# Graph network, middle layers: the node tile is added by GpSimd behind its gathers instead of by VectorE

## The chip, the cores and the metric

The kernel runs on 1 core of one Trainium2 chip. The metric is the device time of one execution in microseconds (us); less is better. The core has five engines that run their own instruction streams and meet at semaphores: TensorE (PE in the rows), VectorE (DVE), ScalarE (ACT), GpSimd (POOL) and SyncE (SP). GpSimd also issues the indirect DMAs (gathers and scatters), SyncE issues most plain DMAs.

## The reference, cut to what matters

A graph of 100,000 nodes with 64 features and 25,000 edges goes through one small graph layer and then through five layers of this form. The change touches the second part.

```python
h = jnp.maximum(_layernorm(x), 0.0)
y = h                                      # x of _L1_gnn_ref
for l in range(5):
    n = _leaky(y @ W1[l] + b1[l]) @ W2[l] + b2[l]
    e = _leaky(edge_attr @ We1[l] + be1[l]) @ We2[l] + be2[l]
    msg = n[src] * e * dot_scale[l]
    agg = jax.ops.segment_sum(msg, dst, num_segments=N)
    out = y + agg * res_w[l]
    y = _layernorm(out) * ln_g[l] + ln_b[l]
return x + y
```

Only nodes that are the target of some edge see `agg`. For every other node the five layers are a chain of five layer norms on one row, and that chain is what the text calls the node work: for a row of the node tile it computes a result `y` and then writes `x + y` to the output.

## The kernel before, in words

**Stages.** The last stage of the program, `layers`, handles the five layers, numbered 0 to 4. In each layer the edges are cut into 25 bodies (`BODIES`) of 1024 edges, and each body of layers 0 to 3 also carries one tile of the node work: 125 partitions x 8 rows x 64 features, fp32. Layer 0 is `first`, layers 1 to 3 are one hardware loop (`middle`) and layer 4 is `last`; layer 4 has no node work. Layers 1 to 3 are called the middle layers here.

**Order.** Each engine has a hand-written list of steps, and each entry is a pair of a distance and a step: `(4, idx)` in a round c works on body c + 4. A round of an engine goes through its list from left to right. `staged` writes the rounds out, four to a turn of a loop. `b.now`, `b.prev` and `b.oldest` are the semaphore values for body b, for body b - 1 and for body b - 4. The last two bodies of a layer (23 and 24) follow separate lists, `closing`.

**Names of a middle layer.**
- `ST` is the edge state: four buffers (`b.w`) of 128 partitions x 16 rows x 64. Rows 8 to 15 are a plain load. Rows 0 to 7 are loaded as well, and are then overwritten by gathers.
- SP: `load_state` (L1528) loads `ST` of body c + 4 and counts `st_in`. Ahead of it in the same round stand `load_ea` (L1507) and `load_nodes` (L1532), which loads `XN`, the node tile, of body c + 4. Behind it stand `store_state` (L1548) and `store_nodes` (L1552), both of body c. The loads of bodies 0 to 3 of a layer are issued at the end of the layer before (L1520).
- POOL: `idx` (L1583) copies eight columns of indices for body c + 4, and `look` (L1592) issues the 8 gathers of body c + 3 once `st_in` of that body has come.
- PE: `turn_src` (L1628) waits for the gathers (`looked`) of body c + 2 and transposes them. `n_final` (L1722) makes the node result of body c in PSUM; it stands ahead of `turn_src` in the round.
- DVE: `n_out` (L2012) scales that result from PSUM into `ON` (two buffers) and counts `sn["out"]`. `n_add` (L2017) adds `XN` to `ON` in place and counts `sn["row"]`.

Two waits on `sn["row"]` matter: `store_nodes` of body c waits for body c's count, and `load_nodes` of body c + 4 waits for body c's count too (`b.oldest`), since it overwrites `XN` of body c. SP issues in order, so whatever stands behind `load_nodes` in its round waits with it:

```python
[(4, load_ea), (4, load_nodes), (4, load_state), (1, load_ahead), (0, store_state), (0, store_nodes)],
```

Of the kernel before, what the change touches and what calls it, by code (L numbers as in the profile page):

```python
# [6 lines left out]
ALU = mybir.AluOpType  # L7
# [16 lines left out]
BODIES = -(-E // BE)  # L24
# [11 lines left out]
CP = 125  # L36
# [116 lines left out]
def wait_apart(eng, passed, *waits):  # L153


    for semaphore, value in waits:
        eng.wait_ge(semaphore, value)
    eng.sem_inc(passed, 1)
# [1223 lines left out]
def layers(nc, v):  # L1382
# [5 lines left out]
    x1_d, st_d, st_rows, xd_d, e_d, out = (v[k] for k in ("x1_d", "st_d", "st_rows", "xd_d", "e_d", "out"))  # L1388
# [4 lines left out]
    S2 = 2 * ET  # L1393
    PAIRS = NB // 2
    TERMS = 1 + LEN[STEPS]
    with semaphores(nc, "ly_", clear=False) as sem, ExitStack() as ctx:
        def sb(name, shape, dt=fp32):
            return ctx.enter_context(nc.sbuf_tensor("ly_" + name, shape, dt))
# [18 lines left out]
        XN = sb("XN", [CP, 4, NB, F])  # L1417
# [14 lines left out]
        ON = sb("ON", [P, 2, NB, F])  # L1432
# [19 lines left out]
        sn = {k: sem("n_" + k) for k in node_sems}  # L1452
# [34 lines left out]
        def all_layers(eng, begin, first, middle, last, tails=(None, None)):  # L1487

            staged(eng, BODIES, *first, layer=0, tail=tails[0])
            with fetched(eng, 1, L - 1, long=True) as l:  # L1490
                begin(l)
                staged(eng, BODIES, *middle, layer=l, tail=tails[1])
            begin(L - 1)
            staged(eng, BODIES, *last, layer=L - 1)
# [71 lines left out]
        @block.gpsimd  # L1566
        def _(pool):
            def first_idx(b):
                pool.wait_ge(s0["ready"], b.oldest)
                nc.gpsimd.tensor_copy(gi[:, b.w, 0:ET], srci[:, bass.ds(b.i * ET, ET)])  # L1570
                nc.gpsimd.tensor_copy(gi[:, b.w, ET:], dsti[:, bass.ds(b.i * ET, ET)]).then_inc(s["idx"], 1)

            def gather_x1(b):

                wait_apart(pool, passed, (s["idx"], b.now), (xd_out[b.w], b.in4()), (rows_clear, b.w + 1))
                for k in range(S2):
                    pool.indirect_dma_start(out=X1[:, b.w, k, :], out_offset=None, in_=x1_d,  # L1577
                                            in_offset=bass.IndirectOffsetOnAxis(ap=gi[:, b.w, k:k + 1], axis=0),
                                            bounds_check=N - 1, oob_is_err=False).then_inc(x1_in[b.w], 16)

            def idx(b):
                pool.wait_ge(s["src_turned"], b.prev if isinstance(b.i, int) and b.i == 0 else b.oldest)
                nc.gpsimd.tensor_copy(gi[:, b.w, 0:ET], pidx[:, bass.ds((b.layer + 1) % 2, 1), bass.ds(b.i * ET, ET)].rearrange("p o k -> p (o k)")).then_inc(s["idx"], 1)  # L1583

            def look(b):


                stored = [(st_out[u], b.value(("layer stored", u), b.layer * (16 * ((BODIES + 1 - u) // 2)) + 16)) for u in (0, 1)]
                wait_apart(pool, passed, (s["idx"], b.now), (st_in[b.w], b.in4(skip=1)),
                           *(stored if isinstance(b.i, int) and b.i == 0 else ()))  # L1590
                for k in range(ET):
                    pool.indirect_dma_start(out=ST[:, b.w, k, :], out_offset=None, in_=st_rows,  # L1592
                                            in_offset=bass.IndirectOffsetOnAxis(ap=gi[:, b.w, k:k + 1], axis=0),
                                            bounds_check=2 * ROWS - 1, oob_is_err=False).then_inc(looked[b.w], 16)

            def last_idx(b):
                if isinstance(b.i, int) and b.i == 0:
                    for u in (0, 1):
                        pool.wait_ge(on_out[u], 16 * (L - 1) * ((BODIES + 1 - u) // 2) + 16)
                pool.wait_ge(sl["gone"], b.at(4, L - 1))  # L1600
                nc.gpsimd.tensor_copy(li[:, b.w, :], lasti[:, bass.ds(b.i * ET, ET)]).then_inc(sl["idx"], 1)

            def scatter(b):
                wait_apart(pool, passed, (sl["idx"], b.at(0, L - 1)), (sl["final"], b.at(0, L - 1)))
                for k in range(ET):
                    pool.indirect_dma_start(out=out, out_offset=bass.IndirectOffsetOnAxis(ap=li[:, b.w, k:k + 1], axis=0),  # L1606
                                            in_=XD[:, b.u, k, :], in_offset=None,
                                            bounds_check=N - 1, oob_is_err=False).then_inc(scattered[b.u], 16)

            def scattered_all(b):  # L1610
                pool.wait_ge(scattered[b.u], b.in2(ET, skip=L - 1))
                pool.sem_inc(sl["gone"], 1)

            def begin(l):
                pool.wait_ge(weights, 1)

            all_layers(pool, begin, [(4, first_idx), (3, gather_x1)],
                       [(4, idx), (3, look)],
                       [(4, idx), (1, last_idx), (0, scatter), (3, look), (0, scattered_all)])

        @block.tensor
# [247 lines left out]
        def _(dve):  # L1869
# [72 lines left out]
            def norm(G):  # L1942
                def step(b):
                    moments(t1, s, b, G, P, t1["var"][:, 0:G])
                return step

            def norm_shifts(done, G):
                def step(b):
                    dve.wait_ge(*done(b))
                    shifts(t1, s, b, G)  # L1950
                return step
# [30 lines left out]
            def n_red(q):  # L1982
                def step(b):
                    dve.wait_ge(sn[f"sq{q}"], b.now)
                    nc.vector.tensor_reduce(WT[:, b.u, 2 * q:2 * q + 2, :, 0], SQ[:, q % 2].rearrange("p a (l f) -> p a l f", f=F),  # L1985
                                            AX.X, ALU.add).then_inc(sn[f"red{q}"], 1)
                return step

            def n_v(q):
                def step(b):  # L1990
                    if q == 0:
                        for k in range(PAIRS):
                            dve.wait_ge(sn[f"red{k}"], b.now)
                        dve.wait_ge(sn[f"ln{L - 1}"], b.prev)
                        nc.vector.scalar_tensor_tensor(RV[:], NV[:, b.w, :], EPS, WT[:, b.u, :, 0, 0], ALU.mult, ALU.add).then_inc(sn["v0"], 1)
                        return
                    n, at = LEN[q], SLOT[q]
                    dve.wait_ge(sn["cf"], b.now)
                    dve.wait_ge(sn[f"s{q - 1}"], b.now)
                    nc.vector.tensor_tensor(SV[:, :, at:at + q + 1], SS[:, b.w, :, 0:q + 1], SS[:, b.w, :, q:q + 1].to_broadcast([CP, NB, q + 1]),  # L2000
                                            ALU.mult).then_inc(sn[f"m{q}"], 1)
                    dve.wait_ge(sn[f"m{q}"], b.now)
                    nc.vector.tensor_tensor(WT[:, b.u, :, q, 1:1 + n], SV[:, :, 0:n], CF[:, b.u, :, BASE[q]:BASE[q] + n], ALU.mult).then_inc(sn[f"w{q}"], 1)  # L2003
                    dve.wait_ge(sn[f"w{q}"], b.now)
                    nc.vector.tensor_reduce(RV[:], WT[:, b.u, :, q, 0:1 + n], AX.X, ALU.add).then_inc(sn[f"v{q}"], 1)
                return step
# [7 lines left out]

            def n_add(b):
                dve.wait_ge(sn["out"], b.now)
                nc.vector.tensor_tensor(ON[0:CP, b.u], ON[0:CP, b.u], XN[:, b.w], ALU.add).then_inc(sn["row"], 1)  # L2017

            def begin(l):
# [10 lines left out]

            def order(enter_, entered_):
                return ([(1, n_v(0)), (1, msg), (1, n_cf)] + enter_ + [(1, scan), (1, n_v(1)), (1, join), (1, add_sums)] + entered_ +
                        [(0, n_out), (1, stats_src), (0, n_add), (1, stats_dst), (1, n_v(2)), (1, norm(S2)), (2, n_red(0)),
                         (1, norm_shifts(lambda b: (s["src_done"], b.prev), S2)), (1, n_v(3)), (3, n_stats), (2, n_red(1)), (3, n_moments),
                         (1, n_v(4)), (2, n_red(2)), (3, n_centre), (2, n_red(3))])

# [4 lines left out]

            closing = [(1, msg), (1, scan), (1, join), (1, add_sums), (1, stats_src), (1, stats_dst), (1, norm(S2)),
                       (1, norm_shifts(lambda b: (s["src_done"], b.prev), S2)), (0, n_out), (0, n_add), (1, n_v(0)), (1, n_cf),
                       (1, n_v(1)), (1, n_v(2)), (1, n_v(3)), (1, n_v(4)), (1, n_out), (1, n_add)]

# [30 lines left out]
```

## Time and profile before

| | us |
|---|---|
| median of 3 runs | 3665.11 |
| lowest and highest of the runs | 3663.23, 3669.7 |
| the profiled execution, its own time | 3664.03 |
| span of its instructions | 3662.4 |
| VectorE busy in the span | 2473.5 |
| TensorE matmuls busy | 2464.5 |
| GpSimd busy | 2046.9 |
| ScalarE busy | 2001.7 |

In the trace the three middle layers lie at about 1770 to 3095 us from the span's start, some 440 us each. The profile gives busy time by engine, instructions in order of time, what ended an engine's idle time ahead of an instruction (in square brackets), and how long a transfer took from issue to landing. "issue" as a releaser means that no other engine or transfer is seen to have released the instruction. Durations of GpSimd are rough.

### The profile page before, as it was taken

How to read it: one execution, taken by the hardware profiler on the slowest of the kernel's cores; microseconds unless marked ns; L12 is line 12 of the kernel's file. 1: busy time of each engine (PE TensorE's matmuls, PEld its weight loads, DVE VectorE, ACT ScalarE, POOL GpSimd, SP SyncE). 2: the span in 40 equal slices, each digit the busy share in tenths (PEclk: the TensorE clock that was granted, in tenths of full speed). 3: DMA queues.
4: the chain of work that ended last, by engine and by line, in shares of the span. 5: the costliest groups of instructions: out<-in, count | busy, mean ns of one | idle time of the engine just before them, and what ended most of it. 6: DMA issues, size and time to landing. Idle time of an engine off the chain costs nothing.

```text
span 3662.4 us, 56175 instructions
## 1 busy us (share of the span) xinstructions
PE 2464.5 (67%) x11786; PEld 1315.8 (36%) x11786; DVE 2473.5 (68%) x9881; ACT 2001.7 (55%) x5224; POOL 2046.9 (56%) x1992
## 2 busy tenths in 40 slices
PE   3777877848997466666577775777667786444333
PEld 2444444423443233333344443444334443111111
DVE  3666666647776477888599985989769996322322
ACT  0222223215665488888478884788758876222222
POOL 3777777750000777776355534555355553677776
PEclk9988888879998688889799997999879997555555
DMA  7654555527775233333233332333323333111210
GB/s 280 202 123 117 142 122 120 139 55 244 254 253 183 60 120 117 116 119 122 94 123 112 115 120 67 122 120 106 112 77 120 121 108 104 65 58 59 70 50 23
DMA packets 283888, 442.61 MB, mean 121 GB/s; under 512 B 111769, under 2 KB 122365, under 8 KB 281600
## 3 DMA queue, kind: packets, MB, share of 16 engines
q1 hardware_dynamic: 189636, 370.86, 30.4%
q0 software_dynamic: 80000, 36.56, 6.6%
q10 hardware_dynamic: 14096, 33.75, 2.4%
q14 instruction: 137, 1.12, 0.1%
q8 instruction: 19, 0.31, 0.0%
HBM read 267.98 MB, written 198.94 MB: 127 GB/s over the span
## 4 chain that ended last, share of the span: by engine, by line
DVE 22%; PE 16%; ACT 15%; issue 9%; POOL 3%; DMA 2%; DVEq 0%; ACTq 0%; POOLq 0%; SPq 0%
DVE ly_WT L1985 6%; ACT ly_NS L1805 4%; ACT ly_NS L1797 3%; DVE ly_t_st L1939 3%; PE banks L1647 3%; PE banks L1722 2%; DVE ly_tn_st L1967 2%; ACT ly_ST L1784 2%; PE banks L1720 2%; PE bank L1677 2%; POOL ly_ST L1592 2%; DVE ly_WT L2003 2%; PE banks L1654 1%; DMA ly_ST<-st_d,ly_gi 1%; PE banks L1628 1%
## 5 line engine op out<-in xcount | busy, mean ns | idle before, releaser
L1592 POOL DMA_INDIRECT ly_ST<-st_d,ly_gi x800 | 861.0, 1076 | 705.2 <-issue 307.3
L1577 POOL DMA_INDIRECT ly_X<-x_d,ly_gi x400 | 412.9, 1032 | 122.3 <-issue 122.3
L862 POOL DMA_INDIRECT agg_d<-fs_sums,fs_addi x200 | 329.7, 1649 | 158.3 <-issue 89.2
L1985 DVE TENSOR_REDUCE ly_WT<-ly_SQ 125x10 f32<-125x640 f32 x400 | 325.0, 813 | 80.3 <-ACT ly_SQ L1826 80.2
L1647 PE MATMUL banks<-ly_XT,wcur 64*128 64x512 f32 x500 | 178.1, 796 | 227.2 <-ACT ly_XDT L1762 227.0
L1700 PE MATMUL banks<-rhs,ly_TT 64*125 64x320 f32 x1600 | 324.2, 508 | 0.0
L1939 DVE BATCH_NORM_STATS2 ly_t_st<-bank 128x6 f32<-128x64 f32 x1000 | 143.5, 217 | 218.0 <-PE bank L1677 217.4
L1826 ACT ACTIVATE ly_SQ<-banks 125x640 f32<-125x640 f32 x400 | 276.4, 692 | 22.3 <-PE banks L1700 18.9
L1628 PE MATMUL banks<-ident,ly_ST 128*128 128x128 f32 x500 | 102.8, 343 | 240.7 <-DMA ly_ST<-st_d,ly_gi 236.6
L874 POOL DMA_INDIRECT fs_G<-in_x_dram,natd x200 | 211.8, 1059 | 80.9 <-issue 57.0
L1797 ACT ACTIVATE ly_NS<-bank,ly_t_nb,ly_t_rs 128x64 f32<-128x64 f32 x800 | 248.1, 443 | 0.0
L1805 ACT ACTIVATE ly_NS<-bank,ly_t_nb,ly_t_rs 128x64 f32<-128x64 f32 x800 | 245.2, 406 | 1.5 <-DVE ly_t_nb L1892 1.5
L1606 POOL DMA_INDIRECT out_dram<-ly_XD,ly_li x200 | 195.8, 979 | 76.2 <-issue 68.7
L1720 PE MATMUL banks<-wrow,ly_SST 48*125 48x512 f32 x200 | 128.2, 725 | 124.7 <-ACT ly_SST L1849 124.5
L1570 POOL COPY ly_gi<-srci 128x8 int32 (+1 forms) x25 | 5.3, 211 | 362.0 <-SPq L1499 362.0
L1908 DVE SCALAR_TENSOR_TENSOR ly_MSG<-banks,wcur,ly_E 128x512 f32<-128x512 f32 x125 | 93.8, 750 | 164.4 <-PE banks L1656 163.7
L1654 PE MATMUL banks<-ly_XT,wcur 128*128 128x512 f32 x250 | 177.1, 797 | 41.2 <-ACT ly_HB L1767 34.2
L1700 PEld LDWEIGHTS banks<-rhs,ly_TT 64*125 64x125 f32 x1600 | 153.8, 206 | 116.7 <-issue 96.7
L1757 ACT ACTIVATE ly_XT<-banks,wcur 128x512 f32<-128x512 f32 x25 | 19.4, 777 | 311.7 <-PE banks L1628 311.7
L1188 PE MATMUL bank<-eat,wall 64*128 64x512 f32 x150 | 106.7, 799 | 121.8 <-ACT fs_E L916 121.8
L1767 ACT ACTIVATE ly_HB<-banks,wcur 128x1024 f32<-128x1024 f32 x125 | 139.2, 1113 | 81.6 <-PE banks L1647 81.6
L1628 PEld LDWEIGHTS banks<-ident,ly_ST 128*128 128x128 f32 x500 | 78.0, 180 | 280.2 <-DMA ly_ST<-st_d,ly_gi 272.5
(347 smaller groups left out, 6503.2 us busy)
## 6 DMA issues: line engine op xcount, KB each, us to landing
ly_ST<-st_d SPq DMA_DIRECT2D x100, 512.0 KB, 5.6
st_d<-ly_NS SPq DMA_DIRECT2D x75, 512.0 KB, 6.1
e_d<-fs_E SPq DMA_DIRECT2D x125, 256.0 KB
ly_E<-e_d SPq DMA_DIRECT2D x125, 256.0 KB, 7.8
st_d<-ly_NS SPq DMA_DIRECT2D x25, 1024.0 KB, 7.2
agg_d<-flags ACTq DMA_DIRECT2D x16, 1566.5 KB, 32.3
ly_XN<-x_d SPq DMA_DIRECT2D x100, 250.0 KB
out_dram<-ly_ON SPq DMA_DIRECT2D x100, 250.0 KB
```

Source lines behind the costliest of these rows:

```text
L862: pool.indirect_dma_start(out=agg_d, out_offset=bass.IndirectOffsetOnAxis(ap=addi[:, i % 2, h:h + 1], axis=0), in_=sums[:, i % 2, h, :], i ...
L1577: pool.indirect_dma_start(out=X1[:, b.w, k, :], out_offset=None, in_=x1_d, in_offset=bass.IndirectOffsetOnAxis(ap=gi[:, b.w, k:k + 1], axi ...
L1592: pool.indirect_dma_start(out=ST[:, b.w, k, :], out_offset=None, in_=st_rows, in_offset=bass.IndirectOffsetOnAxis(ap=gi[:, b.w, k:k + 1], ...
L1628: last = nc.tensor.transpose(IN[:, k * P:(k + 1) * P], ST[:, b.w, 2 * k:2 * k + 2, :].rearrange("p a f -> p (a f)"), ident[:])
L1647: last = nc.tensor.matmul(PS2[:, a * GRP:(a + 1) * GRP], wcur[a * F:(a + 1) * F, W1_C:W1_C + HID], XT[a * F:(a + 1) * F, b.u, :], start=Tr ...
L1654: nc.tensor.matmul(MLP[:], wcur[:, SH_C:SH_C + HID], XT[:, b.u, :], start=True, stop=False, skip_group_check=True)
L1700: last = nc.tensor.matmul(NODES[q % 2][0:CP, a * GRP:a * GRP + LEAD], TT[a * F:(a + 1) * F, b.w, q * CP:(q + 1) * CP], rhs[a * F:(a + 1) * ...
L1797: last = nc.scalar.activation(NS[:, b.u, ET + g, :], BACK_DST[:, g * F:(g + 1) * F], ACT.Identity, bias=t1["nb"][:, g:g + 1], scale=t1["rs ...
L1805: last = nc.scalar.activation(NS[:, b.u, g, :], BACK_SRC[:, g * F:(g + 1) * F], ACT.Identity, bias=t1["nb"][:, ET + g:ET + g + 1], scale=t ...
L1826: nc.scalar.activation(SQ[:, q % 2], NODES[q % 2][0:CP, :].rearrange("p (a c) -> p a c", a=2)[:, :, 0:LEAD], ACT.Square).then_inc(sn[f"sq{ ...
L1939: last = nc.vector.bn_stats(t1["st"][:, g, :], BACK_DST[:, g * F:(g + 1) * F])
L1985: nc.vector.tensor_reduce(WT[:, b.u, 2 * q:2 * q + 2, :, 0], SQ[:, q % 2].rearrange("p a (l f) -> p a l f", f=F), AX.X, ALU.add).then_inc( ...
```

## The change

In layers 1 to 3, for bodies 0 to 22 of each, `n_add` is taken out of the list of VectorE, and a new step `add_nodes` with the same operands and the same count stands at the end of the list of GpSimd, behind `idx` of body c + 4 and `look` of body c + 3. It waits for the count of the body before (`sn["row"]`) and for `n_out` of its own body. Bodies 23 and 24, and layer 0, keep the add on VectorE, with one more wait on the count of the body before, which may now come from GpSimd. That is 69 additions moved (3 layers x 23 bodies).

```diff
+            def add_nodes(b):
+                if isinstance(b.i, int) and b.i >= BODIES - 2:
+                    return
+                pool.wait_ge(sn["row"], b.prev)
+                pool.wait_ge(sn["out"], b.now)
+                nc.gpsimd.tensor_tensor(ON[0:CP, b.u], ON[0:CP, b.u], XN[:, b.w], ALU.add).then_inc(sn["row"], 1)
...
             all_layers(pool, begin, [(4, first_idx), (3, gather_x1)],
-                       [(4, idx), (3, look)],
+                       [(4, idx), (3, look), (0, add_nodes)],
...
             def n_add(b):
                 dve.wait_ge(sn["out"], b.now)
+                dve.wait_ge(sn["row"], b.prev)
                 nc.vector.tensor_tensor(ON[0:CP, b.u], ON[0:CP, b.u], XN[:, b.w], ALU.add).then_inc(sn["row"], 1)
...
             def order(enter_, entered_):
...
-                        [(0, n_out), (1, stats_src), (0, n_add), (1, stats_dst), (1, n_v(2)), (1, norm(S2)), (2, n_red(0)),
+                        [(0, n_out), (1, stats_src), (1, stats_dst), (1, n_v(2)), (1, norm(S2)), (2, n_red(0)),
```

The instruction list of GpSimd at a round of the middle layers' loop, as a difference (minus before, plus changed): L1592 is the 8 gathers of body c + 3, L1582 and L1583 are `idx` of the next round.

```order
@@ -310,4 +313,7 @@
 L157 ISA
 L1592 DMA ly_ST<-st_d,ly_gi 128x64 x8
+L1599 ISA
+L1600 REGISTER_ALU
+L1601 TENSOR_TENSOR ly_ON<-ly_ON,ly_XN 125x512
 L1582 ISA
 L1583 ISA
```

The add stands behind all 8 gathers of its round and ahead of the next round's index copy; nothing else of GpSimd's list moved in the loop.

The instruction list of VectorE at the same place, before (L2012 is `n_out`, L1934 and L1939 are the statistics of the two halves of the edge state, L2017 is `n_add`):

```order
L2012 TENSOR_TENSOR ly_ON<-banks,ly_AL 125x512
L1934 BN_STATS ly_t_st<-bank 128x6 x8
L2017 TENSOR_TENSOR ly_ON<-ly_ON,ly_XN 125x512
L1939 BN_STATS ly_t_st<-bank 128x6 x8
L2000 TENSOR_TENSOR ly_SV<-ly_SS 125x8x3
```

And in the changed kernel, where the line numbers are 7 higher:

```order
L2019 TENSOR_TENSOR ly_ON<-banks,ly_AL 125x512
L1941 BN_STATS ly_t_st<-bank 128x6 x8
L1946 BN_STATS ly_t_st<-bank 128x6 x8
L2007 TENSOR_TENSOR ly_SV<-ly_SS 125x8x3
L2010 TENSOR_TENSOR ly_WT<-ly_SV,ly_CF 125x8x5
```

The add is gone between the two groups of statistics.

SyncE's list is the same in both kernels. At a round it reads (L1527 and L1546 are waits of the state's load and store):

```order
L1532 DMA ly_XN<-x_d 125x512
L1527 ISA x2
L1528 ISA
L1528 REGISTER_ALU
L1528 DMA ly_ST<-st_d 128x1024
L1546 ISA
L1548 ISA
L1548 DMA st_d<-ly_NS 128x1024
L1552 ISA
L1552 DMA out_dram<-ly_ON 125x512
```

The state's load stands behind the load of the node tile, whose wait is for the add's count; what sets that count has moved, the list has not.

## Rows read from the trace of the kernel before

**Rows 1.** Busy time and count by engine, TensorE clock, DMA share, 2300 to 2600 us.

```profile
core 0: us, PE busy (x) PEld busy (x) DVE busy (x) ACT busy (x) POOL busy (x), PEclk, DMA share, GB/s
2300.00:2600.00 300.00, 236.40 (x1208) 139.45 (x1208) 272.16 (x1106) 240.82 (x708) 163.55 (x166) 0.93 0.37 117
```

**Rows 2.** Timeline of GpSimd, one round: start, duration, instruction, idle time before it.

```profile
2440.20 1.03 POOL L1592 DMA_INDIRECT ly_ST<-st_d,ly_gi  x1 [5.39 <-issue]
2441.54 1.00 POOL L1592 DMA_INDIRECT ly_ST<-st_d,ly_gi  x1 [0.31 <-issue]
...
2449.80 1.00 POOL L1592 DMA_INDIRECT ly_ST<-st_d,ly_gi  x1 [0.30 <-issue]
2450.81 0.20 POOL L1583 COPY ly_gi<-pidx 128x8 int32 x1
2455.86 1.02 POOL L1592 DMA_INDIRECT ly_ST<-st_d,ly_gi  x1 [4.84 <-DMA ly_ST<-st_d]
```

**Rows 3.** Timeline of VectorE, the same round: `n_out` and `n_add`.

```profile
2445.97 0.69 DVE L2012 TENSOR_TENSOR ly_ON<-banks,ly_AL 125x512 f32<-125x512 f32 x1
...
2447.95 0.67 DVE L2017 TENSOR_TENSOR ly_ON<-ly_ON,ly_XN 125x512 f32<-125x512 f32 x1
```

**Rows 4.** Timeline of SyncE's queue, the same round and part of the next.

```profile
2448.80 0.31 SPq L1532 DMA_DIRECT2D ly_XN<-x_d  x1
2449.38 0.34 SPq L1528 DMA_DIRECT2D ly_ST<-st_d  x1
2450.17 0.36 SPq L1548 DMA_DIRECT2D st_d<-ly_NS  x1
2450.80 0.31 SPq L1552 DMA_DIRECT2D out_dram<-ly_ON  x1
2451.88 0.38 SPq L1507 DMA_DIRECT2D ly_E<-e_d  x1
2465.11 0.31 SPq L1532 DMA_DIRECT2D ly_XN<-x_d  x1
2466.01 0.35 SPq L1528 DMA_DIRECT2D ly_ST<-st_d  x1
```

**Rows 5.** Timeline of GpSimd, first gathers of bodies 4 and 24, layers 1 to 3.

```profile
1839.52 1.03 POOL L1592 DMA_INDIRECT ly_ST<-st_d,ly_gi  x1 [22.10 <-DMA ly_ST<-st_d]
...
2159.91 1.02 POOL L1592 DMA_INDIRECT ly_ST<-st_d,ly_gi  x1 [5.58 <-DMA ly_ST<-st_d]
...
2278.50 1.03 POOL L1592 DMA_INDIRECT ly_ST<-st_d,ly_gi  x1 [24.37 <-DMA ly_ST<-st_d]
...
2600.32 1.00 POOL L1592 DMA_INDIRECT ly_ST<-st_d,ly_gi  x1 [4.25 <-DMA ly_ST<-st_d]
...
2718.18 1.06 POOL L1592 DMA_INDIRECT ly_ST<-st_d,ly_gi  x1 [23.75 <-DMA ly_ST<-st_d]
...
3041.73 1.00 POOL L1592 DMA_INDIRECT ly_ST<-st_d,ly_gi  x1 [3.60 <-DMA ly_ST<-st_d]
```

**Rows 6.** Timeline of TensorE, `turn_src` of body 24 in layers 1 to 3.

```profile
2184.05 1.06 PE L1628 MATMUL banks<-ident,ly_ST 128*128 128x128 f32 x4
...
2623.72 0.60 PE L1628 MATMUL banks<-ident,ly_ST 128*128 128x128 f32 x4
...
3066.05 0.71 PE L1628 MATMUL banks<-ident,ly_ST 128*128 128x128 f32 x4
```

**Rows 7.** Timeline at body 0 of layer 2, with GpSimd idle: VectorE, then SyncE.

```profile
2268.53 0.69 DVE L2012 TENSOR_TENSOR ly_ON<-banks,ly_AL 125x512 f32<-125x512 f32 x1 [1.91 <-PE banks L1722]
...
2270.24 0.68 DVE L2017 TENSOR_TENSOR ly_ON<-ly_ON,ly_XN 125x512 f32<-125x512 f32 x1
...
2271.95 0.37 SPq L1528 DMA_DIRECT2D ly_ST<-st_d  x1
```

**Rows 8.** Source view of the gathers and of `turn_src`: first and last start; landing time.

```profile
L1592 POOL DMA_INDIRECT ly_ST<-st_d,ly_gi x800: 998/1004/2006, 1774.7 to 3612.1; - x160
...
DMA to landing us min/median/max: 2.2/2.5/8.3
...
L1628 PE MATMUL banks<-ident,ly_ST x500: 269/275/477, 1210.7 to 3615.1; 128*128 128x128 f32 x167
```

**Rows 9.** GpSimd's groups by line and shape: busy us, mean ns of one.

```profile
L393 POOL MEMSET tril<- 128x256 f32 x1 | 0.3, 306 | 0.0
L398 POOL TENSOR_SCALAR_AFFINE_SELECT flip<-flip 128x128 f32<-128x128 f32 x1 | 0.3, 283 | 0.0
L390 POOL MEMSET ident<- 128x128 f32 x1 | 0.2, 204 | 0.3 <-POOLq L2063 0.3
L408 POOL MEMSET epsc<- 128x1 f32 x1 | 0.1, 88 | 0.0
```

**Rows 10.** Timeline of VectorE: the longest instruction of a round with operands in SBUF alone.

```profile
2427.28 1.28 DVE L1914 TENSOR_TENSOR_SCAN ly_AG<-flags,ly_AG,ly_MSG 128x512 f32<-128x512 f32 x1
```

**Rows 11.** Busy time by engine in layer 0, 1170 to 1770 us; columns as in rows 1.

```profile
1170.00:1770.00 600.00, 360.87 (x1599) 195.61 (x1599) 444.16 (x2017) 458.73 (x1389) 422.09 (x452) 0.81 0.34 110
```

## The prediction

> **What bounds the kernel now.** I read the middle layers alone, since nothing else is touched. First the busy table of a steady stretch [rows 1]: VectorE is busy 272.2 of 300 us, ScalarE 240.8, TensorE 236.4, GpSimd only 163.6. Read by itself, this speaks for the change: the fullest engine gives work to the emptiest. A round takes 16.1 us there: the first gathers of bodies 4 and 24 of a layer lie 320.4, 321.8 and 323.6 us apart in layers 1, 2 and 3 [rows 5], over 20 rounds that is 16.0, 16.1 and 16.2.
>
> Then the question that the table cannot answer: why is GpSimd idle, and who waits for its last instruction? The timeline of GpSimd shows 8 gathers from 2440.20 to 2450.80, an index copy, and then 4.84 us of idle time ended by the load of the edge state [rows 2]. So GpSimd's slack is no free time, it is a wait for a transfer. The queue of SyncE shows when that transfer starts: at 2449.38, 0.58 us behind the load of the node tile at 2448.80, which itself came 0.18 us after VectorE's add ended at 2447.95 + 0.67 = 2448.62 [rows 3, 4]. The add's count releases the load of the node tile, SyncE issues in order, the state's load follows, and GpSimd's next gathers need it. Today this runs one way: VectorE's add in round c opens the state's load of body c + 4, and the gathers of body c + 3 run beside that, without any say in it.
>
> **What the change removes.** 69 adds of 0.67 us on VectorE [rows 3], 46.2 us of its work in all. `n_out` stays.
>
> **What it adds, and where.** The add of body c now stands behind the 8 gathers of body c + 3. Here the one-way street becomes a ring: gathers of c + 3, add of c, load of `XN` c + 4, load of `ST` c + 4, gathers of c + 4, add of c + 1, and so on. No link can run beside another. Queued behind the add's wait on GpSimd are the next index copy and the next gathers; queued behind the later count on SyncE are the loads of `XN` and `ST` and the two stores of the round. The wait of the add for `n_out` costs nothing in the steady state: `n_out` ended at 2446.66 [rows 3], 4.1 us ahead of the gathers' end, and it hides still further when rounds get longer.
>
> One turn of the ring, link by link:
> - 8 gathers, first start to last end: 10.60 us [rows 2]; some of them take 1.4 to 1.7 us instead of 1.0, so rounds differ, and I take 10.7.
> - From the last gather to the add: about 0.1 (the index copy that stands there now follows after 0.01 us [rows 2], and the add has a register to prepare).
> - The add on GpSimd, 125 x 512 fp32, two inputs: no row shows one. From below, a memset of 256 columns takes 306 ns and one of 128 takes 204, 0.8 ns a column, so 0.5 us for 512 columns written. An operation that reads and writes 128 columns takes 283 ns, 195 more than a memset of one column at 88, or 1.52 ns a column: 0.87 us for 512. If a second input costs as much again, 1.65 us [rows 9]. I take 1.25, the middle of the last two, since two inputs lie between one input and the same work done twice. Ends for the range: 0.5 and 1.65.
> - Count to the load of `XN`: 0.18; from there to the load of `ST`: 0.58 in most rounds, 0.90 in some [rows 4]; I take 0.66.
> - Issue of the `ST` load to the first gather: 2455.86 - 2449.38 = 6.48 us [rows 2, 4]. Would it be shorter without gathers in flight beside it? At body 0 of layer 2 GpSimd had been idle, and it still took 2278.50 - 2271.95 = 6.55 [rows 5, 7]. I take 6.5, with 0.3 either way.
>
> Sum: 10.7 + 0.1 + 1.25 + 0.18 + 0.66 + 6.5 = 19.4 us a round against 16.1. That it is a ring decides: 3.3 us are lost, not the 0.6 by which the add is longer than on VectorE.
>
> What the Trainium skill says of the add: "GPSIMD Engine Reference", section 3, has the two-input fp32 add of 2048 columns at 4497 ns on GpSimd and 2293 ns on VectorE, 1.96 times slower. By that ratio and the 0.67 us row my estimate would be 1.31 us instead of 1.25, and the time 4 us more.
>
> **From the round to the layer.** The first turn starts at body 4, whose gathers begin about 0.4 us earlier than today, because the add no longer waits for the 1.15 us of statistics: `n_out` ends at 2269.22, the add would end near 2270.6 instead of 2270.92 [rows 7]. Twenty turns lead to the gathers of body 24. Its last gather starts 9.6 us after the first [rows 2], and TensorE's transpose follows that start by 3.0 us where nothing else holds it (3612.1 to 3615.1, the last ones of the program) [rows 8]. So `turn_src` of body 24 moves to the start of body 4's gathers - 0.4 + 388.0 + 12.6 = + 400.2 us:
> - layer 1: 1839.52 + 400.2 = 2239.7, today 2184.05: 55.7 later
> - layer 2: 2278.50 + 400.2 = 2678.7, today 2623.72: 55.0 later
> - layer 3: 2718.18 + 400.2 = 3118.4, today 3066.05: 52.3 later [rows 5, 6]
>
> This already takes off the slack of some 11 us with which gathers run ahead of TensorE today (layer 2: body 24 would be ready at 2600.32 + 12.6 = 2612.9 and is used at 2623.72). Sum 163.0. From there to the end of a layer the order is the same and rounds are VectorE's again; the add of body 22 is off its list, 0.7 us in each of three layers, 2 us. Result: 161 us more. The profiled execution took 3664.03, so 3825; the median of the runs lies 1.1 above it, so **3826 us**.
>
> What is late next: TensorE waits at `turn_src` each round, 3 us or so, and VectorE and ScalarE behind it. The node tile lands later too: its load is issued about 1.5 us after the last gather ends, close to when its statistics are wanted, but with 3 us of spare time a round that is hidden. The granted clock is 0.93 now [rows 1], and less TensorE work may bring it down. In layer 0 it was 0.81 with 361 us of matmuls in 25 bodies, 14.4 us each [rows 11], still under 19.4, so TensorE does not become the limit.
>
> **The rivals.**
> - *The relief counts and the ring does not close.* Place: SyncE's queue at the load of `ST`. If a turn of the ring took no more than 16.1 us, the limit would stay with VectorE, which loses 0.67 us a round: 69 x 0.67 = 46 us less, 3619 us, faster. For it: VectorE at 91% busy. Against it: even with an add of no time at all the links sum to 18.1; gathers and the state's load alone are 17.2. It decides only if the landing time fell under 4.5 us. Chance 3%.
> - *No change.* A turn of 16.6 us would just eat the 11 us of slack in 20 rounds: within 8 us of today's 3665. It needs the same collapse of a link. Chance 2%.
> - *The add is held by VectorE.* Place: the SBUF access of the add, inside the ring. If it has to stand aside for VectorE's instructions, it can take the scan's 1.28 us longer [rows 10], 2.5 us in all: 60 turns x 1.28 = 77 us on top, 3903. For it: single gathers already take 1.4 us instead of 1.0 at times. Against it: VectorE works on PSUM or small tiles most of the time, and waits more. Chance 9%. The Trainium skill, "GPSIMD Engine Reference", section 8, says that GpSimd shares its SBUF interfaces with VectorE and contends with instructions that have two SBUF inputs; it speaks for this rival, and no row here shows a case with both.
> - *The ring closes, but links overlap in ways I do not see* (the add at 0.5 us, the landing at 6.2): 60 x (0.75 + 0.3) = 63 us less, 3763. This is the low end of my own case.
>
> **How the numbers follow.** The forecast case, a ring of 18.4 to 20.0 us, gets 84%: 60 turns x (-1.0 to +0.6) around 3826 give 3766 to 3862. The remaining 2% lie still slower. The range runs from 3770 to 3890, reaching part of the way to the rival of the held add. A measurement of this kernel tells 0.2%, some 7 us, from no change. Faster 3%, within 0.2% 2%, slower 95%.
>
> **What would show it.** In the timeline of the changed kernel each group of 8 gathers should be followed at once by the add, the add by SyncE's load of `XN` 0.2 us later, and the next gathers should start some 8.5 us after the last ones end, released by the load of `ST`, every round, with 19.4 us from one first gather to the next. TensorE's `turn_src` should show a wait for the gathers in most rounds from about body 8 on, where it shows none now. VectorE's busy time should fall by 46 us. I am wrong if the rounds stay near 16 us, if the add shows idle time before it that ends with `n_out`, or if the load of `ST` is issued before the add ends.

## The result and the profile after

The changed kernel takes 3828.8 us (median of 4 runs, 3827.3 to 3833.8) against 3667.0 of the kernel before: a ratio of 1.0444, with a 95% interval of 1.0426 to 1.0462. That is 162 us more; the prediction said 3826, 161 more. The profiled execution took 3833.8 us with a span of 3832.2.

The busy table of the whole profile of the changed kernel:

```profile
span 3832.2 us, 56338 instructions
PE 2555.2 (67%) x11786; PEld 1357.4 (35%) x11786; DVE 2459.3 (64%) x9812; ACT 2004.2 (52%) x5224; POOL 2138.9 (56%) x2061
```

VectorE has 69 instructions fewer and GpSimd 69 more, so the change did what it says. No engine's work explains 162 us. TensorE is busy 90.7 us longer than before (2555.2 against 2464.5) with the same 11786 matmuls; its mean granted clock fell from 0.825 to 0.801. It waits for the gathers in the steady rounds (rows below), so most of this fills time in which it would have waited. A steady stretch of layer 2, in the columns of [rows 1]:

```profile
2500.00:2700.00 200.00, 147.01 (x654) 83.82 (x653) 141.17 (x588) 131.56 (x388) 105.66 (x104) 0.81 0.30 94
```

VectorE was busy 91% in [rows 1] and is busy 71% here. Every engine has slack now, which is what a ring of waits looks like in a busy table.

GpSimd's timeline, two rounds, to be read beside [rows 2]:

```profile
2452.09 1.04 POOL L1592 DMA_INDIRECT ly_ST<-st_d,ly_gi  x1 [6.69 <-issue]
...
2461.27 1.01 POOL L1592 DMA_INDIRECT ly_ST<-st_d,ly_gi  x1 [0.30 <-issue]
2462.30 1.27 POOL L1601 TENSOR_TENSOR ly_ON<-ly_ON,ly_XN 125x512 f32<-125x512 f32 x1
2463.50 0.20 POOL L1583 COPY ly_gi<-pidx 128x8 int32 x1
2470.85 1.03 POOL L1592 DMA_INDIRECT ly_ST<-st_d,ly_gi  x1 [7.15 <-DMA ly_ST<-st_d]
```

and SyncE's queue, as in [rows 4]:

```profile
2463.74 0.31 SPq L1532 DMA_DIRECT2D ly_XN<-x_d  x1
2464.33 0.34 SPq L1528 DMA_DIRECT2D ly_ST<-st_d  x1
```

The ring lies open: gathers end at 2462.28, the add runs 2462.30 to 2463.57, the load of `XN` is issued at 2463.74, that of `ST` at 2464.33, and the next gathers start 6.52 us later. In [rows 4] the load of `ST` was issued before the gathers beside it had ended; now it comes 2.05 us behind them.

The first gathers of bodies 4 and 24 of each middle layer, as in [rows 5]:

```profile
1843.32 1.05 POOL L1592 DMA_INDIRECT ly_ST<-st_d,ly_gi  x1 [6.94 <-DMA ly_ST<-st_d]
...
2229.61 1.03 POOL L1592 DMA_INDIRECT ly_ST<-st_d,ly_gi  x1 [7.32 <-DMA ly_ST<-st_d]
...
2336.46 1.04 POOL L1592 DMA_INDIRECT ly_ST<-st_d,ly_gi  x1 [7.69 <-DMA ly_ST<-st_d]
...
2726.29 1.02 POOL L1592 DMA_INDIRECT ly_ST<-st_d,ly_gi  x1 [8.19 <-DMA ly_ST<-st_d]
...
2833.75 1.04 POOL L1592 DMA_INDIRECT ly_ST<-st_d,ly_gi  x1 [7.89 <-DMA ly_ST<-st_d]
...
3219.82 1.02 POOL L1592 DMA_INDIRECT ly_ST<-st_d,ly_gi  x1 [7.50 <-DMA ly_ST<-st_d]
```

Over 20 rounds these are 19.31, 19.49 and 19.30 us a turn, 19.37 on average, against 16.10 before. TensorE waits for them now, which it never did in a middle layer's steady rounds before; `turn_src` of body 24, as in [rows 6]:

```profile
2241.75 1.11 PE L1635 MATMUL banks<-ident,ly_ST 128*128 128x128 f32 x4 [3.13 <-DMA ly_ST<-st_d,ly_gi]
...
2739.30 1.11 PE L1635 MATMUL banks<-ident,ly_ST 128*128 128x128 f32 x4 [4.07 <-DMA ly_ST<-st_d,ly_gi]
...
3232.19 1.11 PE L1635 MATMUL banks<-ident,ly_ST 128*128 128x128 f32 x4 [3.14 <-DMA ly_ST<-st_d,ly_gi]
```

One thing in this trace was not foreseen. VectorE's timeline around three of GpSimd's adds, at 2366.29 (1.27 us long), 2424.32 (1.28) and 2481.03 (1.28):

```profile
2365.61 1.99 DVE L1893 SCALAR_TENSOR_TENSOR ly_t_d<-ly_t_df 128x16 f32<-128x16 f32 x1
...
2424.19 1.45 DVE L1889 TENSOR_TENSOR ly_tn_tw<-ly_tn_st 125x8 f32<-125x8 f32 x1
...
2480.82 2.59 DVE L1921 TENSOR_TENSOR_SCAN ly_AG<-flags,ly_AG,ly_MSG 128x512 f32<-128x512 f32 x1
```

An operation on 16 columns that takes 0.18 us elsewhere takes 1.99, until GpSimd's add is over, and the scan takes 2.59 instead of 1.28 [rows 10]. I call this the hold: VectorE stands while GpSimd adds. Set against the median of the same operation and shape in the kernel before, 22 rows of VectorE in the middle layers are more than 0.3 us too long, each beside one of the 69 adds, 29.2 us in all; in the kernel before no row is. So two theories stood beside each other for the 162 us: the **ring**, and the **hold**.

### The profile page after: what moved, and what is told of

Its sections match the earlier page's. It is cut to its first block and busy times, and to the rows that moved or that the text cites. A ratio compares the mean times of both kernels' runs of the same rounds, so it can differ in the third digit from the quotient of the medians.

```text
span 3832.2 us, 56338 instructions
## 1 busy us (share of the span) xinstructions
PE 2555.2 (67%) x11786; PEld 1357.4 (35%) x11786; DVE 2459.3 (64%) x9812; ACT 2004.2 (52%) x5224; POOL 2138.9 (56%) x2061
## 5 line engine op out<-in xcount | busy, mean ns | idle before, releaser
L1592 POOL DMA_INDIRECT ly_ST<-st_d,ly_gi x800 | 857.1, 1071 | 783.1 <-DMA ly_ST<-st_d 344.0
L1707 PE MATMUL banks<-rhs,ly_TT 64*125 64x320 f32 x1600 | 363.3, 561 | 0.0
L1635 PE MATMUL banks<-ident,ly_ST 128*128 128x128 f32 x500 | 112.9, 368 | 371.6 <-DMA ly_ST<-st_d,ly_gi 367.5
L1654 PE MATMUL banks<-ly_XT,wcur 64*128 64x512 f32 x500 | 189.6, 844 | 183.2 <-ACT ly_XDT L1769 182.7
L1707 PEld LDWEIGHTS banks<-rhs,ly_TT 64*125 64x125 f32 x1600 | 170.9, 231 | 136.2 <-issue 121.0
L1915 DVE SCALAR_TENSOR_TENSOR ly_MSG<-banks,wcur,ly_E 128x512 f32<-128x512 f32 x125 | 93.8, 750 | 162.4 <-PE banks L1663 162.4
L1764 ACT ACTIVATE ly_XT<-banks,wcur 128x512 f32<-128x512 f32 x25 | 19.4, 777 | 315.0 <-PE banks L1635 315.0
```

The source lines that it names most:

```text
L1635: last = nc.tensor.transpose(IN[:, k * P:(k + 1) * P], ST[:, b.w, 2 * k:2 * k + 2, :].rearrange("p a f -> p (a f)"), ident[:])
L1654: last = nc.tensor.matmul(PS2[:, a * GRP:(a + 1) * GRP], wcur[a * F:(a + 1) * F, W1_C:W1_C + HID], XT[a * F:(a + 1) * F, b.u, :], start=Tr ...
L1707: last = nc.tensor.matmul(NODES[q % 2][0:CP, a * GRP:a * GRP + LEAD], TT[a * F:(a + 1) * F, b.w, q * CP:(q + 1) * CP], rhs[a * F:(a + 1) * ...
```

## The experiments

All times are medians of the runs on one chip beside the kernel before, whose medians there were 3663 to 3667 us; the ratio to it and its 95% interval are given. "A turn" is the distance of the first gathers of bodies 4 and 24 divided by 20, averaged over the three middle layers, from the profile of the run.

**Cut the ring at SyncE, and its control.** In the changed kernel (e1) and in the kernel before (e2):

```diff
-                       [(4, load_ea), (4, load_nodes), (4, load_state), (1, load_ahead), (0, store_state), (0, store_nodes)],
+                       [(4, load_ea), (4, load_state), (4, load_nodes), (1, load_ahead), (0, store_state), (0, store_nodes)],
```

> The changed kernel with one edit in SyncE's list of the middle layers: the load of the edge state stands ahead of the load of the node tile, so that no state load of a round stands behind the add's count of the same body. The add stays on GpSimd behind the gathers. Ring theory (the 162 us come from the ring gathers, add, node tile load, state load, gathers): the ring is cut and rounds fall back from some 19.3 us to VectorE's pace. If nothing else costs, that is 46 us under the kernel before, about 3620. If VectorE's instructions with two inputs in SBUF stand still while the add runs (one took 1.45 us instead of 0.16 in the changed kernel), a round loses 0.67 and gains up to 1.1 to 1.3 us on VectorE, so 3665 to 3710. Rival, that the held VectorE makes the whole loss and the ring none: the time stays at about 3829.

> The control of the run before it: the kernel before with the same edit in SyncE's list, the add still on VectorE. Both theories: no change, 3660 to 3670, since the gathers have 11 us of slack there. If the order of the two loads is worth something by itself, this run shows it and the other has to be read against it.

Measured: e1 3665.3 us, ratio 1.0001 (0.9990 to 1.0012), a turn of 16.09. e2 3669.2, ratio 1.0006 (0.9996 to 1.0016). The swap is worth nothing by itself, and together with the add on GpSimd it takes back all 162 us (what is left of the ring spans two rounds). In e2 the first gathers of body 4 came some 16 us earlier than in the kernel before, so that its "turn" is 16.66 though the time is the same: where the gathers run ahead of TensorE and nobody waits for them, a turn is not the length of TensorE's round. The add costs nothing more in e1, at the low end of what was expected. GpSimd's timeline shows it where it had not stood:

```profile
2442.71 1.27 POOL L1601 TENSOR_TENSOR ly_ON<-ly_ON,ly_XN 125x512 f32<-125x512 f32 x1 [5.42 <-DVE ly_ON L2019]
2443.93 0.18 POOL L1583 COPY ly_gi<-pidx 128x8 int32 x1
2444.27 1.04 POOL L1592 DMA_INDIRECT ly_ST<-st_d,ly_gi  x1 [0.15 <-issue]
```

and VectorE beside it:

```profile
2441.94 0.69 DVE L2019 TENSOR_TENSOR ly_ON<-banks,ly_AL 125x512 f32<-125x512 f32 x1 [1.08 <-PE banks L1729]
2442.63 1.15 DVE L1941 BATCH_NORM_STATS2 ly_t_st<-bank 128x6 f32<-128x64 f32 x8
```

With the loads early, GpSimd is ahead and waits for `n_out`. The add then runs beside statistics that read PSUM, and these keep their 1.15 us. So e1 takes away the hold together with the ring (no row of VectorE is stretched in it), and by itself does not tell which of the two cost the 162 us. The small add below (e4) does.

**Cut the ring at GpSimd (e3).** The add goes ahead of the gathers, SyncE's list is untouched:

```diff
-                       [(4, idx), (3, look), (0, add_nodes)],
+                       [(4, idx), (0, add_nodes), (3, look)],
```

> The changed kernel with the add moved ahead of the gathers in GpSimd's list: in a round first the index copy, then the add of body c, then the gathers of body c + 3. SyncE's list is as before. The state's load for body c + 4 is then issued while the gathers of body c + 3 run, so the ring no longer adds them up: add 1.3, gathers 10.7, next add, 12 us a turn, under VectorE's 16. Ring theory: rounds fall back to 16 to 16.6 us, 3650 to 3710 with the hold on VectorE. In return the gathers of a round wait for the add's input, so TensorE's slack of 11 us goes to about 1. If position in GpSimd's list doesn't matter and only the engine of the add does: 3829.

Measured: 3662.1 us, ratio 0.9994 (0.9983 to 1.0006), a turn of 16.03. The same instructions on the same engine, one place earlier, and the 162 us are gone. Here too no row of VectorE is stretched, so this run, like e1, rules out the engine of the add as the cause, and not the hold.

**Shorten a link (e4).**

```diff
-                nc.gpsimd.tensor_tensor(ON[0:CP, b.u], ON[0:CP, b.u], XN[:, b.w], ALU.add).then_inc(sn["row"], 1)
+                nc.gpsimd.tensor_tensor(ON[0:CP, b.u, 0, 0:8], ON[0:CP, b.u, 0, 0:8], XN[:, b.w, 0, 0:8], ALU.add).then_inc(sn["row"], 1)
```

> The changed kernel with GpSimd's add cut to 8 of 512 columns, with its waits and its count as they were; most of the addition for the node tiles of bodies 0 to 22 is left out of the computation. SyncE's list is as in the changed kernel, so the ring stays closed. Ring theory: the add's link falls from 1.27 to some 0.2 us, 60 turns x 1.07 = 64 us less, 3765, still 100 us slower than before. Rival, that the held VectorE makes the loss: with so short an add nothing is held, and the time falls to 3620 to 3665.

Measured: 3766.1 us, ratio 1.0270 (1.0247 to 1.0294), a turn of 18.39. The small add takes 0.24 us on average, 1.03 less, and a turn is 0.98 shorter. With next to nothing to add the kernel is still 99 us slower than before: the place costs more than the work. And this parts the two theories. No row of VectorE is stretched here, so the hold of VectorE is gone with the long add; yet the time fell by 63 us, and the shorter link alone explains 60 x 1.03 = 62. Nothing is left for the hold: in the changed kernel the ring was the whole loss, within the interval of this run, some 9 us either way.

**Lengthen a link (e7).** One more sum of the same size, from weights into a scratch tile `DM`, ahead of the add. `DM` and its semaphore `dm`, here and in the runs below, are declared in lines not shown:

```diff
             def add_nodes(b):
+                pool.wait_ge(dm, b.prev)
+                nc.gpsimd.tensor_tensor(DM[:], wall[0:CP, 0, 0:NB * F], wall[0:CP, 1, 0:NB * F], ALU.add).then_inc(dm, 1)
```

> The changed kernel with one more link in the ring: a second sum of the same size on GpSimd between the gathers and the add, from weights in SBUF into a scratch tile. Ring theory: 60 turns x 1.3 us = 78 us more than the changed kernel, 3905. In the ring VectorE waits each round, so the hold costs little. If the time followed the held VectorE alone, the second sum would cost about as much as the first; if neither, it would stay at 3829.

Measured: 3880.4 us, ratio 1.0601 (1.0571 to 1.0630), a turn of 20.11. That is 52 us above the changed kernel where 78 were expected. The sum moved the next link by 1.05 us, not 1.3:

```profile
2460.68 1.11 POOL L1601 TENSOR_TENSOR ly_DM<-wall 125x512 f32<-125x512 f32 x1
2461.73 1.28 POOL L1606 TENSOR_TENSOR ly_ON<-ly_ON,ly_XN 125x512 f32<-125x512 f32 x1
```

and the average turn grew by 0.74 us only, since gathers and landing together were 0.3 us shorter than in the changed kernel. Direction and order of size speak for the ring; why those two links shrank is open.

**Move the add inside the gathers (e10).** Behind the sixth of eight:

```diff
-                       [(4, idx), (3, look), (0, add_nodes)],
+                       [(4, idx), (3, look_most), (0, add_nodes), (3, look_rest)],
```

> The changed kernel with the add behind the sixth of the eight gathers instead of behind the eighth; SyncE's list as before. Ring theory: the ring loses two gathers, 2 x 1.30 = 2.6 us, 19.4 - 2.6 = 16.8 us a turn; against 16.1 that is 0.7 x 20 = 13 us a layer later, of which the slack of 11 us takes most, so some 2 us a layer: 3670, and with VectorE held in some rounds up to 3710. If only the order add before or after the gathers mattered, or the engine: 3800 to 3829.

Measured: 3704.3 us, ratio 1.0097 (1.0079 to 1.0115), a turn of 16.69 (expected 16.8). Two gathers fewer in the ring bring back 125 of 162 us. The upper part of the expected range came out. TensorE shows no wait for gathers in the middle layers here, so the ring, though it turns in 16.69 us, no longer bounds the kernel; 26 rows on VectorE are stretched again, 22.8 us in all. Most of the 38 us that are left go with the hold and not with the ring.

**The relief of VectorE alone.** e6 has both edits, the small add on GpSimd and the state loaded first; e9 is the kernel before with VectorE's add cut to the same 8 columns for bodies 0 to 22:

```diff
+            def n_add_small(b):
+                dve.wait_ge(sn["out"], b.now)
+                nc.vector.tensor_tensor(ON[0:CP, b.u, 0, 0:8], ON[0:CP, b.u, 0, 0:8], XN[:, b.w, 0, 0:8], ALU.add).then_inc(sn["row"], 1)
...
-                        [(0, n_out), (1, stats_src), (0, n_add), (1, stats_dst), (1, n_v(2)), (1, norm(S2)), (2, n_red(0)),
+                        [(0, n_out), (1, stats_src), (0, n_add_small), (1, stats_dst), (1, n_v(2)), (1, norm(S2)), (2, n_red(0)),
```

> Both edits at once: GpSimd's add cut to 8 of 512 columns (most of the addition for bodies 0 to 22 is left out of the computation) and the state's load ahead of the node tile's load in SyncE's list. Ring open and nothing held: what is left is the relief of VectorE by 69 adds of 0.67 us. If VectorE sets the pace, 3620. If the others follow close behind it, 3630 to 3660. The difference to the run with the state first and the whole add is what the add costs while it runs.

> The kernel before with VectorE's add of the middle layers cut to 8 of 512 columns for bodies 0 to 22 (most of that addition is left out of the computation); GpSimd and SyncE are as before. It measures the relief of VectorE alone, with no ring and no add on GpSimd. Theory of the prediction's first rival (VectorE sets the pace): 69 x 0.6 us less, 3620 to 3625. Theory after the run with both edits (the time freed turns into a longer wait for TensorE's transpose right behind it): no change, 3658 to 3667.

Measured: e6 3663.6 us, ratio 0.9988 (0.9977 to 1.0000); e9 3663.8, ratio 0.9991 (0.9981 to 1.0001). Taking the add off VectorE is worth some 3 us, if anything, not 46. What ended VectorE's idle time from 2300 to 2600 us (total, times, longest), first in the kernel before:

```profile
DVE ly_t_st L1939 <- PE bank L1677: 8.7, 15, 0.8
```

then in e6 and in e9, for the same line:

```profile
DVE ly_t_st L1946 <- PE bank L1684: 20.9, 19, 1.4
DVE ly_t_st L1939 <- PE bank L1677: 15.0, 17, 1.3
```

In e6, 12.2 us more in 18.6 rounds is 0.66 us a round, the length of the whole add (0.67). In e9 it is 6.3 us more, 0.34 a round, of the 0.52 that the cut frees there (0.67 to 0.15). The statistics of the target half stood right behind the add and wait for TensorE; VectorE now reaches them earlier and waits longer. Which chain of waits sets the 16.1 us round of the kernel before, no run shows.

**The hold alone (e5).** The kernel before, with an additional sum on GpSimd behind the gathers of each of 75 bodies, without any count that others need:

```diff
+            def dummy(b):
+                pool.wait_ge(dm, b.prev)
+                nc.gpsimd.tensor_tensor(DM[:], wall[0:CP, 0, 0:NB * F], wall[0:CP, 1, 0:NB * F], ALU.add).then_inc(dm, 1)
...
-                       [(4, idx), (3, look)],
+                       [(4, idx), (3, look), (0, dummy)],
```

> The kernel before, with the add where it was on VectorE, and one additional sum of the same size on GpSimd behind the gathers of each of the 75 bodies of the middle layers, from weights in SBUF into a scratch tile that nobody reads; it waits for and counts nothing of the others. There is no ring. Ring theory with nothing else: 3665 to 3670. If VectorE is held while GpSimd adds: up to 75 x 1.1 to 1.3 us on the fullest engine, less its idle time of some 1.5 us a round, 3690 to 3750.

Measured: 3740.1 us, ratio 1.0203 (1.0179 to 1.0228), a turn of 16.98. Work that nobody waits for, on the emptiest engine, costs 73 us. GpSimd's sum and VectorE's rows in one round:

```profile
2452.97 1.10 POOL L1601 TENSOR_TENSOR ly_DM<-wall 125x512 f32<-125x512 f32 x1
```

```profile
2452.44 0.20 DVE L2012 TENSOR_REDUCE ly_RV<-ly_WT 125x8 f32<-125x48 f32 x1
2452.56 1.57 DVE L1889 TENSOR_TENSOR ly_t_tw<-ly_t_st 128x16 f32<-128x16 f32 x1
2454.05 0.20 DVE L1890 TENSOR_TENSOR ly_t_df<-ly_t_st 128x16 f32<-128x16 f32 x1
```

The 16-column operation ends 0.06 us after the sum. It stands in the middle of the norm's short chain, and the average turn is 0.88 us longer. Over the middle layers 64 rows of VectorE are more than 0.3 us longer than the median of their shape in the kernel before, 58.8 us in all, and each lies beside a sum; the one hit most often is a product of 125 x 24. On the page of the run VectorE is busy 2533.6 us against 2473.5, with the same 9881 instructions. TensorE's granted clock was a little lower too (0.91 against 0.93 in layer 2, 2280 to 2600 us), and what that adds was not separated.

**The hold at another place (e8, e11).** The same sum ahead of the gathers, released by `n_out`, so that it runs beside the statistics read from PSUM. In e8 the sums of bodies 23 and 24 waited for `n_out` too, in e11 they did not:

```diff
             def dummy(b):
                 pool.wait_ge(dm, b.prev)
+                if not (isinstance(b.i, int) and b.i >= BODIES - 2):
+                    pool.wait_ge(sn["out"], b.now)
...
-                       [(4, idx), (3, look), (0, dummy)],
+                       [(4, idx), (0, dummy), (3, look)],
```

> The kernel before with the additional sum of the run e5 (125 x 512, from weights into a scratch tile, 75 times), but placed ahead of the gathers in GpSimd's list and released by VectorE's scaling of the node result. It then runs beside VectorE's statistics of the source half (L1934 of the kernel before), which read PSUM. Hold theory (GpSimd's add stops VectorE only where that has two inputs in SBUF): the 1.1 us sum ends before VectorE's own add begins, so nothing is held and the time is 3660 to 3675. Rival, that the sum of e5 cost 73 us through the gathers or the work of GpSimd as such: again 3730 to 3745.

> The run e8 without its fault. In e8 the additional sums of bodies 23 and 24 also waited for VectorE's scaling, which kept the first gathers of the next layer back (2230 us against 2211 in layer 2). Here these two wait for nothing of VectorE. Hold theory: the sum runs beside statistics read from PSUM, nothing is held, 3660 to 3672. Rival, that a sum on GpSimd costs VectorE or the gathers something wherever it stands: 3695 and more, as e8.

Measured: e8 3697.4 us, ratio 1.0082 (1.0065 to 1.0099), but with a turn of 16.18, near the 16.10 of before. Its 31 us lay between the layers, where the last sums kept the next layer's gathers back: my fault, not the hold's. e11: 3671.0, ratio 1.0019 (1.0010 to 1.0029), a turn of 16.18. Of the 73 us of e5 some 7 are left; the same 75 sums cost a tenth when they run beside instructions that read PSUM. Three rows of VectorE are stretched in e11, 1.9 us in all, against 64 in e5.

**One input instead of two (e12).** The run e5 with a copy in place of the sum; the wait ahead of it is for the same count and stands apart from the copy (`wait_apart`):

```diff
-                pool.wait_ge(dm, b.prev)
-                nc.gpsimd.tensor_tensor(DM[:], wall[0:CP, 0, 0:NB * F], wall[0:CP, 1, 0:NB * F], ALU.add).then_inc(dm, 1)
+                wait_apart(pool, passed, (dm, b.prev))
+                nc.gpsimd.tensor_copy(DM[:], wall[0:CP, 0, 0:NB * F]).then_inc(dm, 1)
```

> The run e5 with the additional sum replaced by a copy of the same width, 125 x 512, from weights in SBUF into the scratch tile: one input instead of two, at the same place behind the gathers, 75 times. If any reading instruction of GpSimd holds VectorE's instructions with two inputs in SBUF for as long as it runs (some 0.5 us by GpSimd's slope of 0.8 ns a column): 75 x up to 0.5 us, 3680 to 3700, with stretched rows on VectorE. If only an instruction with two inputs holds: 3660 to 3670 and no stretched row.

Measured: 3699.2 us, ratio 1.0093 (1.0079 to 1.0107), a turn of 16.48. That is 36 us more than the kernel before, half of what the sum cost in e5. The copy takes 0.62 us, and rows of VectorE beside it are stretched as well, to the copy's end.

## Why the prediction was right, and where it was not

**The ring** was right, link by link. Averaged over the 60 turns of the middle layers: gathers 10.76 us (predicted 10.7), from the last gather's end to the issue of the `ST` load 2.14 (0.1 + 1.25 + 0.18 + 0.66 = 2.19), from there to the first gather 6.47 (6.5). Sum 19.37, predicted 19.4. The add, of which no row had existed, took 1.27 us, as a row over all 69 of them shows:

```profile
L1601 POOL TENSOR_TENSOR ly_ON<-ly_ON,ly_XN x69: 1267/1274/1292, 1835.0 to 3232.3; 125x512 f32<-125x512 f32 x69
```

The estimate took the middle of one input (0.87) and the same work done twice (1.65), 1.25, and came within 0.02. Part of that is luck: the two ends came from another operation at 128 columns, and the copy of e12, one input at the same size, took 0.62, not 0.87. The ratio of 1.96 of the Trainium skill ("GPSIMD Engine Reference", section 3) gave 1.31: the trace lies between the two.

**From the round to the layer** was right. From `turn_src` of body 0 to that of body 24 the three layers took 384.9, 386.3 and 388.3 us before and 438.9, 443.6 and 439.3 after: 54.0, 57.4 and 51.0 more, 162.4 in all, predicted 163.0. The 2 us taken off for the ends of the layers did not appear: from `turn_src` of body 24 to the next layer's body 0 it was 53.4 us before and 53.9 after, and 54.0 and 53.6. Small misses cancelled: measured from `turn_src` of body 0, the gathers of body 4 began 0.1 us later on average than before, not 0.4 earlier, and a turn was 0.03 us shorter than 19.4.

**Where TensorE would begin to wait** was wrong. "From about body 8 on" assumed that rounds stay at 16.1 us until the slack of 11 us is used up. Waits for the gathers began at body 12 in layers 1 and 2 and at body 11 in layer 3; until then rounds were already some 17.2 us long (`turn_src` at 2417.45, 2434.74, 2451.78 and 2469.06). The stretched rows above lie in these rounds. The total did not suffer, because the ring sets when body 24 comes, whoever fills the time until then.

**VectorE's busy time** was to fall by 46 us; it fell by 14.2, from 2473.5 to 2459.3, since held instructions count as busy. The difference of 32 us fits the 29.2 us of the 22 stretched rows.

**The first rival** had the wrong price. It said that with an open ring VectorE would set the pace and 3619 us would come out. e6 and e9 measured 3664: VectorE, at 91% busy, was not the limit at the place where the add stood. The forecast did not rest on it, but the first reading of the busy table did, and a better placed add would have been promised 46 us that are not there.

**The third rival** had the right contention and, in this kernel, the wrong victim. It let the add stand aside for VectorE, 2.5 us long, 3903 us. In the trace the add keeps 1267 to 1292 ns in all 69 cases, and it is VectorE that stands. All 22 stretched rows lie in the first rounds of a layer, before TensorE begins to wait for the gathers: the last three begin at 1985.66, 2480.82 and 2957.57, the first waits end at 2006.55, 2502.95 and 2980.20. What those rounds lost, the ring would have taken anyway, so the hold cost nothing to speak of here, as e4 showed. In e5, with VectorE near 90% busy and no ring, it came with a loss of 73 us. The sentence of the Trainium skill ("GPSIMD Engine Reference", section 8), that the engines contend where VectorE's instruction has two inputs in SBUF, agrees with the traces: all 22 stretched rows have two inputs in SBUF, while statistics read from PSUM kept 1.15 us.

What stays open: the stretched rows of e5 carry 58.8 of its 73 us, the rest has no row, and neither have most of e11's 7 us.

## What to carry to other kernels

Before moving an instruction behind others on a second engine, follow its semaphore to everything that waits for it, through the queues that issue in order, and see whether the path comes back to the instructions it now stands behind; if it does, their durations add up, whatever the busy table says. Where it must move, put it ahead of the long work or keep the transfer out of the queue behind it: either one cost nothing here. An engine that is 91% busy need not be the limit: cut the instruction to a few columns first and see what comes out. Here that gave 3 us and not 46. And look at what the moved instruction runs beside: the same 75 sums cost 73 us in one place and 7 in another.

## What the runs showed of the hardware that I had not expected

While GpSimd's add or copy on SBUF runs, VectorE's instructions with two inputs in SBUF stand until it ends, however small they are: 16 columns took 1.57 us beside a sum of 1.10 (e5), and ended 0.06 us after it. The held row can begin well ahead of GpSimd's: the one at 2365.61 in the changed kernel needs 0.18 us and the add's row begins at 2366.29, so it was held before that row began. From when on GpSimd holds it, these rows don't show. It works the other way as well; in the changed kernel GpSimd's next small copy waits for the scan that had been held and ends with it, at 2483.4:

```profile
2482.24 1.14 POOL L1583 COPY ly_gi<-pidx 128x8 int32 x1
```

And in e4 the add of 8 columns, 0.2 us elsewhere, took 1.18 beside the scan, which kept its 1.28:

```profile
2908.59 1.28 DVE L1921 TENSOR_TENSOR_SCAN ly_AG<-flags,ly_AG,ly_MSG 128x512 f32<-128x512 f32 x1
2908.67 1.18 POOL L1601 TENSOR_TENSOR ly_ON<-ly_ON,ly_XN 125x8 f32<-125x8 f32 x1
```

In both cases the scan's row begins first, by 0.21 us in the changed kernel and by 0.08 here, and once it is the scan that stands and once the add; what decides that is open. A copy with one input (0.62 us) holds VectorE too (e12). GpSimd's 125 x 512 sum took 1.27 us with one input written in place and 1.10 with all three tiles apart; why is not known.
